# High and low parts for the recurrence input of tiles 2 to 4 and for five of the eight expert chunks

## The diff under test

For tiles 1 to 4 the down products of chunks 6 to 10 become `split_product`. Their gated activations are rounded to float32r by ScalarE (`round_hidden`), and VectorE subtracts to get the low part (`split_hidden`), both one chunk after the multiply. For tiles 2 to 4 the three projections become `split_product` too, with one rounding (`round_first_input`) and one subtraction (`split_first_input`) of each tile's input. The two weights are split once, in tiles 0 and 1. `act` slots of the split chunks now come free after the subtraction and no longer after the down product. `xm` shares memory with `x3`, and `y` with `um`, and three small buffers move into `act`; the waits on `y_out` and on the last product move accordingly.

```diff
--- before.py
+++ after.py
@@ -37,6 +37,8 @@
 
 UP, SIDE, XUP, XDOWN, DOWN = 0, NS, 2 * NS, 2 * NS + NE, 2 * NS + 2 * NE
 SPLIT_BLOCKS = 2 * NS + NE
+
+SPLIT = (6, 7, 8, 9, 10)
 W1C = (3 * NS + 2 * NE) * P
 
 GATES_AT, MOD_AT, RANK_AT, LAST_AT = 2, 5, 7, 9
@@ -81,6 +83,14 @@
         w1_lo = sb("w1_lo", [P, SPLIT_BLOCKS * P], F32R)
         wd_sb = sb("wd_sb", [P, NK * P])
         act = sb("act", [P, 4, T])
+        h_hi = sb("h_hi", [P, LAG, T], F32R)
+        h_lo = sb("h_lo", [P, LAG, T], F32R)
+        x0_hi = sb("x0_hi", [P, T], F32R)
+        x0_lo = sb("x0_lo", [P, T], F32R)
+        w0_hi = sb("w0_hi", [P, 3 * P], F32R)
+        w0_lo = sb("w0_lo", [P, 3 * P], F32R)
+        wd_hi = sb("wd_hi", [P, len(SPLIT) * P], F32R)
+        wd_lo = sb("wd_lo", [P, len(SPLIT) * P], F32R)
         Fb = sb("Fb", [P, T])
         Cb = sb("Cb", [P, T])
         Gb = sb("Gb", [P, TB * PAD])
@@ -89,7 +99,7 @@
         seeds = sb("seeds", [P, TB * PAD])
         ones_R = sb("ones_R", [P, TB * PAD])
         mask_H = sb("mask_H", [P, T])
-        post = sb("post", [P, 5 * T])
+        post = sb("post", [P, 3 * T])
         w0_sb = sb("w0_sb", [P, 3 * P])
         w2_sb = sb("w2_sb", [P, 2 * P])
         w3_sb = sb("w3_sb", [P, P + 2 * P * RANK])
@@ -113,22 +123,21 @@
         st6 = sb("st6", [P, 6])
         mv = sb("mv", [P, 2])
         rs = sb("rs", [P, 2])
-        xn = sb("xn", [P, P])
         aeT = sb("aeT", [P, B])
         hT = sb("hT", [P, B])
         ysT = sb("ysT", [P, B])
-        ysq = sb("ysq", [P, B])
-        wsq = sb("wsq", [P, P])
+        ysq, wsq, xn = (act[:, 3, i * P:(i + 1) * P] for i in range(3))
         dT = sb("dT", [P, B])
         route = sb("route", [P, 6, T // P * NE])
         gates_T = sb("gates_T", [T // P * NE, P])
         red = sb("red", [P, 6, T // P])
 
-        x2, xm, x3, um, y = (post[:, i * T:(i + 1) * T] for i in range(5))
+        x2, x3, um = (post[:, i * T:(i + 1) * T] for i in range(3))
+        xm, y = x3, um
         w1_raw = post[:, 0:SPLIT_BLOCKS * P]
         XB = um
         gate_rows = [g_rows[:, e, :] for e in range(6)] + [w3_sb[:, P + i * T:P + (i + 1) * T] for i in range(2)]
-        assert B * RANK == T and SPLIT_BLOCKS * P <= 3 * T
+        assert B * RANK == T and SPLIT_BLOCKS * P <= 2 * T
 
         class Layer0:
 
@@ -190,6 +199,10 @@
         gates_out, gated = sem("gates_out"), sem("gated")
         gates_in = [sem(f"gates_in{e}") for e in range(NE)]
         chunk_done = sem("chunk_done")
+        hid_hi, hid_lo = sem("hid_hi"), sem("hid_lo")
+        x0_rounded, x0_split = sem("x0_rounded"), sem("x0_split")
+        w0_rounded, w0_split, wd_rounded, wd_split = (
+            sem("w0_rounded"), sem("w0_split"), sem("wd_rounded"), sem("wd_split"))
         x2_ready, xm_ready, x3_ready, um_ready = sem("x2_ready"), sem("xm_ready"), sem("x3_ready"), sem("um_ready")
         y_out = sem("y_out")
         end_x2, end_xm, end_mod, end_mul, end_x3 = (
@@ -234,6 +247,15 @@
             if n > 0:
                 pe.wait_ge(drained[s], n)
             return pair[s], filled[s]
+
+        def split_count(t, k):
+
+            return (t - 1) * len(SPLIT) + SPLIT.index(k) + 1
+
+        def split_before(t, k):
+
+            c = split_count(t, k) - LAG - 1
+            return (c // len(SPLIT) + 1, SPLIT[c % len(SPLIT)]) if c >= 0 else None
 
         block = ctx.enter_context(nc.Block())
 
@@ -366,9 +388,27 @@
             def activate(t, k):
                 n = TILES[t][1]
                 ps, read = wait_filled(a, f"z{t}.{k}")
-                if t > 0 or k >= 4:
-                    a.wait_ge(chunk_done, t * NK + k - 4 + 1)
+                old = (t, k - 4) if k >= 4 else (t - 1, k + NK - 4)
+                if old[0] >= 1 and old[1] in SPLIT:
+                    a.wait_ge(hid_lo, split_count(*old))
+                elif old[0] >= 0:
+                    a.wait_ge(chunk_done, old[0] * NK + old[1] + 1)
                 nc.scalar.activation(act[:, k % 4, 0:n], ps[:, 0:n], ACT.Silu if k < NS else ACT.Gelu).then_inc(read, 1)
+
+            def round_hidden(t, k):
+                n = TILES[t][1]
+                a.wait_ge(gated, t * NE + k - NS + 1)
+                before = split_before(t, k)
+                if before is not None:
+                    a.wait_ge(chunk_done, before[0] * NK + before[1] + 1)
+                i = (split_count(t, k) - 1) % LAG
+                nc.scalar.copy(h_hi[:, i, 0:n], act[:, k % 4, 0:n]).then_inc(hid_hi, 1)
+
+            def round_first_input(t):
+                a.wait_ge(x_in[t], 16)
+                if t > 2:
+                    wait_filled(a, f"c{t - 1}")
+                nc.scalar.copy(x0_hi[:, 0:TILES[t][1]], tile(X, t)).then_inc(x0_rounded, 1)
 
             def round_input(t):
                 a.wait_ge(x1_ready, t + 1)
@@ -391,8 +431,6 @@
             def output(t):
                 n = TILES[t][1]
                 ps, read = wait_filled(a, f"last{t}")
-                if t > 0:
-                    a.wait_ge(y_out, 16 * t)
                 nc.scalar.copy(y[:, 0:n], ps[:, 0:n]).then_inc(read, 1)
 
             gates(0)
@@ -433,6 +471,10 @@
                         nc.scalar.activation(hT[:, :], ps[:, 0:B], ACT.Gelu,
                                              bias=vec_sb[:, V_B1:V_B1 + 1]).then_inc(read, 1)
                     activate(t, k)
+                    if t > 0 and k - 1 in SPLIT:
+                        round_hidden(t, k - 1)
+                    if k == 6 and t + 2 < NT:
+                        round_first_input(t + 2)
                     if t == 0:
                         if k == XA_AT:
                             generated("xa", XA[:, :], V_B2)
@@ -443,12 +485,17 @@
                             nc.scalar.copy(XBT[:, :], ps[:, :]).then_inc(read, 1)
                         if k in (7, 8):
                             round_w1(k - 7)
+                        if k == 9:
+                            nc.scalar.copy(w0_hi[:, :], w0_sb[:, :]).then_inc(w0_rounded, 1)
+                        if k == 10:
+                            a.wait_ge(wd_in, 16)
+                            c = slice((SPLIT[0] - NS) * P, (SPLIT[-1] + 1 - NS) * P)
+                            nc.scalar.copy(wd_hi[:, :], wd_sb[:, c]).then_inc(wd_rounded, 1)
                     if k == 8 and t + 1 < NT:
                         round_input(t + 1)
                     if k == LAST_AT + 1 and t > 0:
                         output(t - 1)
             ps = pair[PLACE[f"last{END}"][0]]
-            a.wait_ge(y_out, 16 * END)
             for h, c in END_PIECES:
                 a.wait_ge(end_last, h + 1)
                 nc.scalar.copy(y[:, c], ps[:, at(h)]).then_inc(end_y, 1)
@@ -608,9 +655,25 @@
                 nc.vector.scalar_tensor_tensor(out=h, in0=ps[:, 0:n], scalar=0.5, in1=h, op0=ALU.mult,
                                                op1=ALU.mult).then_inc(read, 1)
 
+            def split_hidden(t, k):
+                n = TILES[t][1]
+                c = split_count(t, k)
+                i = (c - 1) % LAG
+                v.wait_ge(hid_hi, c)
+                nc.vector.tensor_tensor(h_lo[:, i, 0:n], act[:, k % 4, 0:n], h_hi[:, i, 0:n].bitcast(F32),
+                                        ALU.subtract).then_inc(hid_lo, 1)
+
+            def split_first_input(t):
+                n = TILES[t][1]
+                v.wait_ge(x0_rounded, t - 1)
+                nc.vector.tensor_tensor(x0_lo[:, 0:n], tile(X, t), x0_hi[:, 0:n].bitcast(F32),
+                                        ALU.subtract).then_inc(x0_split, 1)
+
             def second_residual(t):
                 c0, n = TILES[t]
                 v.wait_ge(chunk_done, (t + 1) * NK)
+                if t > 0:
+                    wait_filled(v, f"last{t - 1}")
                 nc.vector.scalar_tensor_tensor(out=x2[:, 0:n], in0=acc[:, 0:n], scalar=0.25, in1=tile(X, t),
                                                op0=ALU.mult, op1=ALU.add).then_inc(x2_ready, 1)
                 v.wait_ge(x2_ready, t + 1)
@@ -621,8 +684,6 @@
                 c0, n = TILES[t]
                 if t == 0:
                     v.wait_ge(d_ready, 1)
-                else:
-                    wait_filled(v, f"last{t - 1}")
                 ps, read = wait_filled(v, f"mod{t}")
                 nc.vector.tensor_tensor(by_batch(x3[:, 0:n]), by_batch(ps[:, 0:n]), per_batch(dT, c0, n),
                                         ALU.mult).then_inc(read, 1)
@@ -633,6 +694,8 @@
                 n = TILES[t][1]
                 if t == 0:
                     v.wait_ge(own_ready, 3)
+                else:
+                    v.wait_ge(y_out, 16 * t)
                 ps, read = wait_filled(v, f"rank{t}")
                 nc.vector.tensor_tensor(um[:, 0:n].rearrange("p (g n) -> p g n", n=BANK),
                                         ps[:, 0:n].rearrange("p (g n) -> p g n", n=BANK),
@@ -677,6 +740,19 @@
                     normalise(t + 1)
                 for k in range(NK):
                     multiply(t, k)
```

(35 more changed lines are left out.)

## The program it belongs to

```python
x = x + L0(x, cond)   # f, i = sigmoid(x Wf + bf), sigmoid(x Wi + bi); c = x Wh + bh
                      # normalised gates, two scans over the 32 steps of a batch row
x = x + L1(x, cond)   # below
x = x + L2(x, cond)   # modulated product with one 128x128 weight
x = x + L3(x, cond)   # base layer plus a rank-8 layer of each batch row

# L1, for every one of the N = 4096 rows (128 features):
for e in range(2):                       # shared experts, hidden width 256 each
    h = silu(x @ s_w1[e].T) * (x @ s_w3[e].T)
    shared += h @ s_w2[e].T
for e in range(8):                       # routed experts, hidden width 128 each
    h = gelu(x @ r_w1[e].T)
    routed += h @ r_w2[e].T * gates_full[:, e]     # top-2 gates
out = (shared / 2 + routed) / 4
```

## The kernel as it stood

| | |
|---|---|
| median of three runs | 265.89 us (265.86 to 266.12) |
| the profiled execution's own time | 266.15 us |
| its span in the trace | 264.1 us |
| PE busy | 246.0 us, 93% of the span, 806 matmul records |
| DVE busy | 175.4 us, 66% |
| ACT busy | 118.2 us, 45% |
| chain that ended last | PE 84%, DVE 8%, ACT 4% |
| PE rows of `acc<-act,wd_sb` | 192 records, 90.3 us busy, 592 ns mean |
| PE rows of `pair<-X,w_sb` | 48 records, 26.2 us busy, 684 ns mean |

### Its profile

How to read it: one execution, slowest core, us unless ns; L and a number is a source line. 1 busy time by engine, 2 the same in 40 slices (tenths; PEclk the granted TensorE clock), 3 DMA queues, 4 the chain that set the end, 5 groups by cost and what they waited for, 6 DMA issues and landing times.

```text
span 264.1 us, 2374 instructions
## 1 busy us (share of the span) xinstructions
PE 246.0 (93%) x806; PEld 142.3 (54%) x806; DVE 175.4 (66%) x267; ACT 118.2 (45%) x150; POOL 10.6 (4%) x36
## 2 busy tenths in 40 slices
PE   3679799999999999999999999999999999897985
PEld 1324256565665555656755556557554565553433
DVE  0698879599997853498977633878465537625343
ACT  1667457959442344483433316835313153331121
POOL 7600000000000000000000000000000000000000
PEclk9887999999999999999999999999999999999999
DMA  6960062000059201000491001002870020090011
GB/s 188 392 258 0 1 231 83 10 0 0 0 150 375 117 0 40 2 1 0 156 413 71 2 0 79 0 0 63 299 281 0 0 81 1 13 295 14 0 79 40
DMA packets 9163, 24.68 MB, mean 93 GB/s; under 512 B 1344, under 2 KB 2368, under 8 KB 9024
## 3 DMA queue, kind: packets, MB, share of 16 engines
q1 hardware_dynamic: 8832, 24.26, 25.5%
q10 hardware_dynamic: 288, 0.27, 0.3%
q0 software_dynamic: 32, 0.00, 0.1%
HBM read 22.31 MB, written 2.23 MB: 93 GB/s over the span
## 4 chain that ended last, share of the span: by engine, by line
PE 84%; DVE 8%; ACT 4%; issue 2%; DMA 1%; DVEq 0%
PE acc L762 29%; PE pair L756 28%; PE pair L762 15%; PE pair L837 5%; PE pair L778 3%; PE pair L862 1%; DMA X<-xT 1%; DVE act L608 1%; ACT act L371 1%; PE pair L941 1%; DVE Cb L489 0%; ACT L422 0%; ACT L420 0%; DVE g_rows L505 0%; DVE post L614 0%
## 5 line engine op out<-in xcount | busy, mean ns | idle before, releaser
L371 ACT ACTIVATE act<-pair 128x1024 f32<-128x1024 f32 (+1 forms) x60 | 51.4, 858 | 111.0 <-PE pair L756 105.1
L762 PE MATMUL acc<-act,wd_sb 128*128 128x512 f32 x192 | 90.3, 592 | 0.0
L756 PE MATMUL pair<-xs_hi,w_hi 128*128 128x512 f32 x112 | 52.6, 539 | 1.4 <-DVE act L608 1.4
L762 PEld LDWEIGHTS acc<-act,wd_sb 128*128 128x128 f32 x192 | 36.3, 189 | 31.3 <-issue 28.0
L605 DVE TENSOR_TENSOR act<-act,g_rows 128x1024 f32<-128x1024 f32 (+1 forms) x30 | 30.3, 1008 | 32.2 <-ACT act L371 32.2
L756 PE MATMUL pair<-xs_hi,w_lo 128*128 128x512 f32 x112 | 36.3, 394 | 0.0
L756 PE MATMUL pair<-xs_lo,w_hi 128*128 128x512 f32 x112 | 36.0, 391 | 0.0
L756 PEld LDWEIGHTS pair<-xs_hi,w_hi 128*128 128x128 f32 x112 | 20.4, 189 | 21.9 <-issue 16.0
L762 PE MATMUL pair<-X,w_sb 128*128 128x512 f32 x48 | 26.2, 684 | 4.5 <-DMA X<-xT 4.5
L605 DVE TENSOR_TENSOR act<-act,w_sb 128x1024 f32<-128x1024 f32 (+1 forms) x10 | 10.1, 1011 | 22.3 <-ACT act L371 22.3
L756 PEld LDWEIGHTS pair<-xs_hi,w_lo 128*128 128x128 f32 x112 | 21.0, 188 | 6.5 <-issue 2.2
(11 more groups left out here) (143 smaller groups left out, 234.8 us busy)
## 6 DMA issues: line engine op xcount, KB each, us to landing
g_rows<-gates_dram SPq DMA_DIRECT2D x18, 512.0 KB, 6.8
g_rows<-gates_dram SPq DMA_DIRECT2D x12, 256.0 KB, 4.4
w_sb<-gates_dram SPq DMA_DIRECT2D x6, 512.0 KB, 8.9
X<-xT SPq DMA_DIRECT2D x3, 512.0 KB, 10.4
outT<-post SPq DMA_DIRECT2D x3, 512.0 KB, 2.6
w_sb<-w SPq DMA_DIRECT2D x1, 1088.0 KB, 9.7
post<-w SPq DMA_DIRECT2D x2, 512.0 KB, 6.1
w_sb<-gates_dram SPq DMA_DIRECT2D x4, 256.0 KB, 4.6
```

The costliest lines, as they stand in the source:

```text
L371: nc.scalar.activation(act[:, k % 4, 0:n], ps[:, 0:n], ACT.Silu if k < NS else ACT.Gelu).then_inc(read, 1)
L756: mm = nc.tensor.matmul(ps[:, c], w, x[:, c], start=first and w is w_hi and x is x_hi, stop=last and x is x_lo)
L762: mm = nc.tensor.matmul(ps[:, c], w, x[:, c], start=first, stop=last)
```

## Timing with the edit

Faster: a run takes 0.74% less time than it did.

The changed kernel takes 264.36 us (median of 20 runs, 262.80 to 266.00), the kernel before 265.98 us in the same series. The ratio is 0.9926, with a 95% interval of 0.9905 to 0.9947: by the ratio about 2.0 us faster (0.0074 x 266), where 5.3 us were forecast.

The account below looks back on a forecast made before the run. TensorE was taken to bound the stretch where nearly all of the change acts; 6.7 - 0.4 (weight subtraction) - 1.0 (end) = 5.3 us saved, giving 260.6 us, range 258.8 to 263.0.

Parts of the forecast that it names:

- TensorE bounds the stretch: Where nearly all of the change acts, TensorE is busy 48.96 of 49.00 us at full granted clock.
- about 0.31 us: Saving on TensorE per 1024-column product converted from whole (1.70 us) to split (1.40 us apart); half at 512 columns.
- 6.7 us: Removed from TensorE's path: 4.6 us tiles 1 to 3 down products, 0.9 us tile 3 projections, 1.2 us tile 4.
- the projections of tile 2: Three projections that would save 0.9 us, counted as nothing because TensorE already waits for VectorE right behind them.
- VectorE's 0.53 us: Existing wait of TensorE for VectorE right behind tile 2's three projections, taken to cancel their saving.
- that fits into the idle: Chunks 7 to 11: about 1.1 us VectorE, 1.0 us ScalarE added per step, fitting 12 and 27 us idle of 49.
- a small subtraction taken at about its own length: The small weight subtraction ahead of the wait behind tile 2's projections; 0.4 us subtracted from the saving.
- The end: Tile 4: late rounding, output copy and chunk 10's low part, with little work left for TensorE; 1.0 us lost.
- The strongest way to slower: Each of 20 split steps makes TensorE wait 0.6 us for low part or free slot: about 266.6 us; slower 0.03.

## Looking back

### Why the prediction was wrong

**What held: where the saving is.** The forecast said that TensorE bounds the stretch, that a split product of 1024 columns saves about 0.31 us against a whole one, and that 6.7 us would go from TensorE's path. Its own rows give 1.70 - 1.40 = 0.30 us for a product, and the measured saving is larger: where nothing new waited, seven converted products shortened a stretch from 39.50 to 37.09 us, 0.34 us each. TensorE's busy time fell by 7.2 us in all, the projections of tile 2 included. The Trainium skill says in "FP8 and Floating Point Precision" (TensorE Precision Notes) that true FP32 makes four passes through the array. By that note a whole product is four passes, against three float32r matmuls here; the trace agrees, with two records and about 0.86 us for each whole matmul of 512 columns against 0.23 us for each of the three split ones.

**What held: the projections of tile 2 bring nothing.** The forecast counted zero for the three projections of this tile, since TensorE already waits for VectorE behind them. With the two misplaced instructions described below both moved, the stretch that holds them (from the routing logits of tile 1 to layer 2's product of tile 0) took 29.92 us against 30.07 us before. The wait that took up the saving was a new one, 0.97 us for ScalarE's first activation in tile 1, and ScalarE had itself waited for VectorE's recurrence; the forecast had pointed at VectorE's 0.53 us, one product later.

**The step that failed, and the main cause: "that fits into the idle".** The forecast compared the extra passes (about 1.1 us on VectorE and 1.0 us on ScalarE in each of five chunks) with the idle time of a 49 us stretch, and let them cost nothing except at the end. The sum does fit: VectorE is busy 43.07 of 49 us afterwards. But VectorE's program is one fixed sequence, and new subtractions (two in tiles 1 and 2, one in tiles 3 and 4) were put ahead of the rank mask's multiply at chunk 8. That multiply drains the PSUM pair which the last products of layer 3 take next, three uses later with three pairs. The forecast had no term for what stands behind the new passes in that sequence. TensorE waited 0.76, 0.76, 0.16 and 0.90 us for it in tiles 1 to 4. With that one multiply moved ahead of the subtractions, and all work kept, the kernel took 261.64 us instead of 264.36 us. So the main cause of the missing gain is this order: 2.7 us, and the four stretches ahead of the last products are 2.73 us shorter together in its trace. The Trainium skill asks in "Perfetto Trace Analysis" (Optimization Strategy) to find the gaps on the engine in question and the semaphore behind each; here that finds a PSUM pair to be drained, and not an operand of the waiting product.

**The second step that failed: a small subtraction taken at about its own length.** The forecast took off 0.4 us for the recurrence weight's low part at the end of tile 0 (the pass is 0.55 us long). It cost 1.9 us with what follows it: TensorE stood still 0.70 us for it, and the projections behind the wait ran at a granted clock of 0.57 between 56 and 60 us, so that six passes took 4.41 us instead of 2.82 us; the gates of the recurrence came late, and VectorE idled 1.42 us for them. With the weight's two passes made earlier in tile 0, and nothing else changed, the kernel took 262.32 us instead of 264.36 us, and the stretch was 1.86 us shorter. How much of it is the wait and how much the clock has not been separated. The Trainium skill describes in "TensorE: Matmul & The Clock Gate" (What's actually happening) a gate with just two levels, 1.2 and 2.4 GHz. The trace agrees, as pairs of matmuls start 0.85 us apart in this stretch and 0.45 us apart outside of it.

**The end was about right.** The forecast took 1.0 us off for it, against a saving of about 0.8 us on the last tile's five chunks. In the trace the late rounding and low part of chunk 10 cost 0.99 us there, as forecast. With the two instructions moved and those five chunks whole again, the time was the same within the intervals (259.80 against 259.51 us), and the tail was 0.33 us shorter.

**The sum.** With the mask's multiply and the weight's passes both moved, and nothing else changed, the kernel took 259.51 us (ratio to the kernel before 0.9739). The forecast of 260.6 us was in fact one for a kernel with neither loss, and 1.1 us too high for it: by an estimate 0.7 us from 0.34 instead of 0.31 us on the worth of 22 products of 1024 columns (15 + 3 + 4), and the 0.4 us taken off for the weight. The missing 3.3 us (5.3 forecast, 2.0 measured), and more, were two places in VectorE's order: 2.7 us and 1.9 us. The strongest way to slower that the forecast named, waits for low parts and free slots at each of the 20 split steps, did not happen: the one new wait of that kind that the trace lists is 0.47 us, at chunk 10 of the last tile.

### What to carry to other kernels

When a change adds passes to an engine that is not the bottleneck, the idle time of a stretch is only half of the question. List what stands behind each new pass in that engine's queue, and ask of each whether the bottleneck engine waits for it, as an operand or because it frees a buffer that is due for reuse. A new wait of the bottleneck can cost more than its own length: here 0.70 us of waiting, right behind a stretch of very small matmuls, cost 1.9 us with what followed. Moving the pass that causes it to an earlier idle place is worth trying first.

### What the runs showed of the hardware

A lower granted clock in the first 30 us goes with part of the spread between runs. The 20 runs of the changed kernel lie between 262.80 and 266.00 us; the mean granted clock of a whole run does not put them in order (263.02 us at 0.980, 264.32 us at 0.987). Two profiled runs of almost the same program (both instructions moved, and the same with the last tile's chunks whole again) differ by 1.45 us already at the logits of tile 1 (53.98 and 52.53 us), ahead of which their programs are the same. Busy times and granted clock from 6 to 30 us, the kernel with the last tile split first:

```profile
6.00:30.00 24.00, 20.12 (x42) 8.99 (x41) 18.29 (x45) 15.06 (x20) 4.91 (x18) 0.79 0.48 186
```

```profile
6.00:30.00 24.00, 18.97 (x45) 8.23 (x43) 19.48 (x47) 15.77 (x21) 5.15 (x18) 0.86 0.46 186
```

TensorE is busy 20.12 us there instead of 18.97 us. A mean of 0.79 against 0.86 over 24 us is an estimated 1.7 us of full-speed clock (24 x 0.07), enough for the 1.45 us; whether the spread of the 20 runs has the same cause is not shown. For a difference of a few tenths of a microsecond the lengths of stretches, between starts of the same instructions, say more than the total times here.

I had not expected that a stop of 0.70 us can be followed by half clock. Just ahead of it TensorE did the logits, matmuls of only 8 columns, and in both traces with this stop the clock fell behind it (0.57 from 56 to 60 us, 0.63 from 57 to 61 us). The kernel before does the same logits without the stop, and its granted clock stays at 1.00.
